# A recommender tower: the last 256 samples' layers in two rounds of 128, the last gram in quarters between other work

**Profile.** How to read it: one execution, slowest core, us unless ns; L and a number is a source line. 1 busy time by engine, 2 the same in 40 slices (tenths; PEclk the granted TensorE clock), 3 DMA queues, 4 the chain that set the end, 5 groups by cost and what they waited for, 6 DMA issues and landing times.

```text
span 377.8 us, 14152 instructions
## 1 busy us (share of the span) xinstructions
PE 350.1 (93%) x6288; PEld 314.6 (83%) x6288; DVE 256.8 (68%) x732; ACT 133.8 (35%) x215; POOL 245.6 (65%) x260
## 2 busy tenths in 40 slices
PE   0786988999999999999999999999999999999987
PEld 0775887998799878997899888998889887998765
DVE  2999898922999069970999349980899429990220
ACT  2798122423124342313422234213432244313322
POOL 5777777777777777777777776776767666730000
PEclk9998999999999999999999999999999999999999
DMA  6974522232212322232222322223222311210000
GB/s 228 409 275 132 196 59 54 57 120 58 59 50 57 121 57 67 72 97 80 57 55 56 120 52 53 77 51 121 52 51 57 113 52 46 57 28 3 3 2 0
DMA packets 14013, 31.72 MB, mean 84 GB/s; under 512 B 5389, under 2 KB 6413, under 8 KB 13954
## 3 DMA queue, kind: packets, MB, share of 16 engines
q0 software_dynamic: 8192, 16.79, 16.8%
q1 hardware_dynamic: 5762, 14.04, 10.3%
HBM read 30.81 MB, written 0.01 MB: 82 GB/s over the span
## 4 chain that ended last, share of the span: by engine, by line
PE 81%; DVE 5%; ACT 5%; issue 4%; DMA 3%; SPq 1%; ACTq 0%
PE flip_ps L382 36%; PE gram_ps L404 13%; PE mlp_ps L430 11%; PE flip_ps L362 9%; PE mlp_ps L439 7%; DVE marks L582 5%; PE mlp_ps L432 4%; DMA feats<-small_rows 2%; ACT marks L696 2%; ACT hi L708 1%; PE pairs_ps L415 1%; ACT feats L629 1%; DMA emb<-tbl,idx 1%; PE mlp_ps L449 1%; DVE pair_dots L568 0%
## 5 line engine op out<-in xcount | busy, mean ns | idle before, releaser
L344 POOL DMA_INDIRECT emb<-tbl,idx x256 | 245.4, 958 | 88.4 <-issue 57.9
L582 DVE TENSOR_SCALAR marks<-id_cols,row_no 125x256 fp32r<-125x256 int16 x672 | 206.8, 384 | 1.9 <-PE flip_ps L382 1.9
L382 PE MATMUL flip_ps<-marks,hi 125*128 125x256 f32 x688 | 169.1, 287 | 13.6 <-DVE marks L582 13.5
L382 PE MATMUL flip_ps<-marks,lo 125*128 125x256 f32 x688 | 165.7, 283 | 0.4 <-issue 0.4
L382 PEld LDWEIGHTS flip_ps<-marks,hi 125*128 125x128 f32 x688 | 131.5, 191 | 17.4 <-issue 14.7
L382 PEld LDWEIGHTS flip_ps<-marks,lo 125*128 125x128 f32 x688 | 131.6, 191 | 0.0
L560 DVE STREAM_TRANSPOSE dots<-gram_ps 128x864 f32<-128x864 f32 (+1 forms) x32 | 25.3, 826 | 95.5 <-PE gram_ps L404 94.5
L629 ACT COPY feats<-flip_ps 128x512 f32<-128x512 f32 x40 | 33.2, 830 | 118.9 <-PE flip_ps L382 116.4
L404 PEld LDWEIGHTS gram_ps<-feats 128*27 128x27 f32 x4096 | 44.4, 104 | 23.8 <-issue 20.2
L546 ACT COPY feats<-flip_ps 128x512 f32<-128x512 f32 x64 | 45.0, 725 | 44.1 <-PE flip_ps L362 44.0
L404 PE MATMUL gram_ps<-feats 128*27 128x27 f32 x4096 | 53.5, 192 | 5.8 <-issue 5.2
(11 more groups left out here) (25 smaller groups left out, 65.9 us busy)
## 6 DMA issues: line engine op xcount, KB each, us to landing
emb<-tbl,idx POOLq DMA_INDIRECT x256
id_cols<-ids_in_pairs SPq DMA_DIRECT2D x6, 640.0 KB
feats<-small_rows SPq DMA_DIRECT2D x5, 512.0 KB, 7.2
id_cols<-ids_in_pairs SPq DMA_DIRECT2D x4, 256.0 KB, 6.0
dense_sb<-dense_columns SPq DMA_DIRECT2D x4, 256.0 KB, 8.9
w1p_sb<-w_pairs SPq DMA_DIRECT2D x1, 702.0 KB
hT<-small_rows SPq DMA_DIRECT2D x1, 640.0 KB, 13.0
w1p_sb<-small_rows SPq DMA_DIRECT2D x1, 640.0 KB, 14.2
```

Of the source, the lines that this page charges most:

```text
L344: nc.gpsimd.indirect_dma_start(emb[:, v, (f - 1) * P:f * P], None, tables[order[f - 1]][:, :], bass.IndirectOffsetOnAxis(ap=idx[:, t, orde ...
L382: last = nc.tensor.matmul(flip_ps[:, m % FLIP_BANKS, 2 * (s % 2):2 * (s % 2) + 2, :], part[s][0:R[s], half * x + c, :], marks[0:R[s], MARK ...
L582: last = nc.vector.tensor_scalar(marks[0:R[s], MARKS_AT[h] + c, :], id_cols[0:R[s], s, :], row_no[0:R[s], s, half * x + c:half * x + c + 1 ...
```

**Old kernel.**

| What | Value |
|---|---|
| Time, median of 3 runs | 380.93 us (380.86 to 381.18) |
| The profiled execution: time, span | 379.74 us, 377.8 us |
| TensorE (PE) busy, share of the span | 350.1 us, 93% |
| VectorE (DVE) busy | 256.8 us, 68% |
| ScalarE (ACT) busy | 133.8 us, 35% |
| GpSimd (POOL) busy | 245.6 us, 65% |
| Chain that ended last: PE, DVE, ACT, issue | 81%, 5%, 5%, 4% |
| Granted TensorE clock, mean | 0.995 of full speed |

**Reference program.**

```python
e = jnp.stack([tbl_0[ids[:, 0]], ..., tbl_25[ids[:, 25]]], axis=1)     # 2048 x 26 x 128
combined = jnp.concatenate([dense[:, None, :], e], axis=1)            # 2048 x 27 x 128
inter = jnp.einsum('bfd,bgd->bfg', combined, combined)[:, I, J]        # I, J: the 351 pairs above the diagonal
z = jnp.concatenate([dense, inter], axis=1)
h = jnp.concatenate([z, dense], axis=1)                               # 607 columns
h = jnp.maximum(h @ W_top1 + b_top1, 0.0)                             # 512
h = jnp.maximum(h @ W_top2 + b_top2, 0.0)                             # 256
y = h @ W_top3                                                        # 1
```

**Patch.** The last pair's network is done in two rounds. Round 7 does the first 128 samples (quads 0 and 1, tile 14) and round 8 the other 128 (quads 2 and 3, tile 15), each with all six steps and the third layer, so that each of their products has 128 columns in place of 256. The first round asks only for tile 14 in `xT`. The quarters of the gram of tile 15 stand one by one between `layer`, `pair_rows` and `third_layer` of the pair before, and `pair_rows` of tile 15 comes after the fifth step of round 7. The output buffer gets two halves, with a semaphore each. The text of all other pairs is the same in effect.

```diff
+        rounds = pairs + 1
+        def pair_of(r):
+            return min(r, pairs - 1)
+        def quads_of(r):
+            return range(QUADS) if r < pairs - 1 else range(QUADS // 2) if r == pairs - 1 else range(QUADS // 2, QUADS)
...
-            def layer(i, q):
-                bank = mlp_ps[:, q % 2, 0:2 * P]
+            def layer(r, q):
+                i, quads = pair_of(r), quads_of(r)
+                of, tiles_of = slice(Y * quads.start, Y * quads.stop), slice(quads.start // 2, quads.stop // 2)
+                bank = mlp_ps[:, q % 2, of]
                 if q == 0:
-                    pe.wait_ge(s_xT, 2 * i + 2)
+                    pe.wait_ge(s_xT, 2 * i + tiles_of.stop)
...
             layer(last - 1, H1C)
-            for part in range(PIECES):
-                gram(tiles - 1, part)
-                if part == 1:
-                    pair_rows(tiles - 2)
+            gram(tiles - 1, 0)
+            pair_rows(tiles - 2)
+            gram(tiles - 1, 1)
             layer(last - 1, H1C + 1)
-            pair_rows(tiles - 1)
+            gram(tiles - 1, 2)
             third_layer(last - 1)
+            gram(tiles - 1, 3)
             for q in range(H1C + H2C):
                 layer(last, q)
+                if q == H1C:
+                    pair_rows(tiles - 1)
             third_layer(last)
+            for q in range(H1C + H2C):
+                layer(last + 1, q)
+            third_layer(last + 1)
...
             keep_pairs(tiles - 2)
             activate(pairs - 2, range(H1C + 1, H1C + H2C))
+            keep_y(pairs - 2)
+            activate(pairs - 1, range(H1C + 1))
             keep_pairs(tiles - 1)
-            keep_y(pairs - 2)
-            activate(pairs - 1, range(H1C + H2C))
+            activate(pairs - 1, range(H1C + 1, H1C + H2C))
             keep_y(pairs - 1)
+            activate(pairs, range(H1C + H2C))
+            keep_y(pairs)
```

More of the change, by code:

```diff
@@ L117, in tower @@
         hT = sb("hT", [P, H1C + H2C, 2 * P])
-        y_sb = sb("y_sb", [P, Y])
+        y_sb = sb("y_sb", [P, 2, Y])
         h1T, h2T = hT[:, 0:H1C, :], hT[:, H1C:H1C + H2C, :]
@@ L173, in tower @@
         s_act = sem("mlp_activations")
-        s_out = sem("out_stored")
+        s_out = [sem(f"out_stored_{b}") for b in range(2)]
         block = ctx.enter_context(nc.Block())
@@ L280, in load_dense, with store @@
                              ).then_inc(s_dense[i // 2 % 2], 16)
[L282 to L286, removed]
+            def store(r):
+                i, quads = pair_of(r), quads_of(r)
+                sp.wait_ge(s_act, STEPS * (r + 1))
+                sp.dma_start(out[2 * P * i + Y * quads.start:2 * P * i + Y * quads.stop, :].rearrange(
+                    "(j n) o -> j (n o)", n=Y),
+                    bass.AP(tensor=y_sb, offset=2 * Y * QUAD * quads.start + Y * (r % 2),
+                            ap=[[2 * Y * QUAD, len(quads)], [1, Y]])).then_inc(s_out[r % 2], 16)
             sp.dma_start(idx[:, 0, :], ids_by_sample[:, 0, :]).then_inc(s_idx[0], 16)
@@ L325, in _ @@
                     load_dense(i + 1, 2)
-            store(pairs - 2)
-            store(pairs - 1)
-            sp.wait_ge(s_out, 16 * pairs)
+            for r in range(pairs - 2, rounds):
+                store(r)
+            for b in range(2):
+                sp.wait_ge(s_out[b], 16 * len(range(b, rounds, 2)))
         @block.gpsimd
@@ L417, in pair_rows @@
                 last.then_inc(s_pairs, 1)
-            def layer(i, q):
-                bank = mlp_ps[:, q % 2, 0:2 * P]
+            def layer(r, q):
+                i, quads = pair_of(r), quads_of(r)
+                of, tiles_of = slice(Y * quads.start, Y * quads.stop), slice(quads.start // 2, quads.stop // 2)
+                bank = mlp_ps[:, q % 2, of]
                 if q == 0:
-                    pe.wait_ge(s_xT, 2 * i + 2)
-                if q != 1 and (i or q):
-                    pe.wait_ge(s_act, STEPS * i + max(q - 1, 0))
+                    pe.wait_ge(s_xT, 2 * i + tiles_of.stop)
+                if q != 1 and (r or q):
+                    pe.wait_ge(s_act, STEPS * r + max(q - 1, 0))
                 if q < H1C:
@@ L430, in layer @@
                         nc.tensor.matmul(bank, w1p_sb[0:CHUNK, c, q * P:(q + 1) * P],
-                                         xT[0:CHUNK, c, :, :], start=(c == 0), stop=False)
+                                         xT[0:CHUNK, c, tiles_of, :], start=(c == 0), stop=False)
                     last = nc.tensor.matmul(bank, w1d_sb[:, q * P:(q + 1) * P],
-                                            dense_sb[:, i % DENSE_PAIRS, :], start=False, stop=True)
+                                            dense_sb[:, i % DENSE_PAIRS, of], start=False, stop=True)
                 else:
@@ L436, in layer, with third_layer @@
                         if q == H1C:
-                            pe.wait_ge(s_act, STEPS * i + c + 1)
+                            pe.wait_ge(s_act, STEPS * r + c + 1)
                         last = nc.tensor.matmul(bank, w2_sb[:, c, (q - H1C) * P:(q - H1C + 1) * P],
-                                                h1T[:, c, :], start=(c == 0), stop=(c == H1C - 1))
+                                                h1T[:, c, of], start=(c == 0), stop=(c == H1C - 1))
                 last.then_inc(s_mm, 1)
-            def third_layer(i):
+            def third_layer(r):
                 for c in range(H2C):
-                    pe.wait_ge(s_act, STEPS * i + H1C + c + 1)
-                    for j in range(QUADS):
+                    pe.wait_ge(s_act, STEPS * r + H1C + c + 1)
+                    for j in quads_of(r):
                         last = nc.tensor.matmul(mlp_ps[QUAD * j:QUAD * j + 1, 0, 0:Y], w3_sb[:, c:c + 1],
@@ L649, in keep_pairs, with activate, keep_y @@
                 nc.scalar.copy(xT[0:CHUNK, :, t % 2, :], pairs_ps[0:CHUNK, :, :]).then_inc(s_xT, 1)
-            def activate(i, chunks):
+            def activate(r, chunks):
+                of = slice(Y * quads_of(r).start, Y * quads_of(r).stop)
                 for q in chunks:
-                    act.wait_ge(s_mm, STEPS * i + q + 1)
+                    act.wait_ge(s_mm, STEPS * r + q + 1)
                     h, b, c = (h1T, b1_sb, q) if q < H1C else (h2T, b2_sb, q - H1C)
-                    nc.scalar.activation(h[:, c, :], mlp_ps[:, q % 2, 0:2 * P], ACT.Relu,
+                    nc.scalar.activation(h[:, c, of], mlp_ps[:, q % 2, of], ACT.Relu,
                                          bias=b[:, c:c + 1]).then_inc(s_act, 1)
[L659 to L664, removed]
+            def keep_y(r):
+                act.wait_ge(s_mm, STEPS * (r + 1))
+                if r >= 2:
+                    act.wait_ge(s_out[r % 2], 16 * (r // 2))
+                nc.scalar.copy(y_sb[:, r % 2, :], mlp_ps[:, 0, 0:Y]).then_inc(s_act, 1)
             def keep_lookups(i, groups):
```

**Predicted.** TensorE was taken to set the end of the last 20 us; 2.65 us of idle gaps less 1.0 for a hand-off and some tenths gave 1.6 to 2.0, so 1.8 off 380.93: 379.1 us, between 377.8 and 381.2.

**Outcome.** The edit saved 0.53% of the run time.

The changed kernel took 380.85 us (378.71 to 383.18, 22 runs), the kernel before beside it 383.08 us (379.80 to 385.52, 22 runs). The two medians are 2.23 us apart. The ratio of the times is 0.9947, with a 95% interval of 0.9923 to 0.9970: about 2.0 us less (1.1 to 2.9).

A forecast was written before the change was run, and what follows sets the result against it.

The forecast's parts named there:

- a sum over the last stretch alone: Last 20 us: 2.65 us of gaps less 1.0 for the hand-off and some tenths, 1.6 to 2.0 us off.
- The gaps to be won: TensorE's idle time in the old tail: three gaps of 1.61, 0.55 and 0.49 us, together 2.65 us.
- The waits of 0.55 us for the layout of tile 15 and of 0.49 us for a copy: TensorE's waits before the last layers; five steps of the first round were to fill both.
- The stop of 1.61 us: TensorE issues nothing inside the gram of tile 15; most of this gap was expected to go with quarters between other work.
- That halving the products costs about nothing: Last pair's layers: 0.217 us per 256-column product against 0.11 per 128-column one with fresh weights, so no added time.
- The forecast's rival: Weight loads not hidden under 128 columns: 96 products take 3.8 us more, ending at 382.7 us; slower by over 0.2% had 0.14.
- The hand-off between the rounds: Last activation, third layer and copy of y with nothing beside them: 1.1 us at the old end, perhaps 1.0 here.

The follow-up runs named there:

- that of the second: The changed kernel, unchanged, timed again beside the kernel before: 379.99 us against 382.38, ratio 0.9944 (0.9914 to 0.9974).

**Why the prediction was right, and where it was too generous.**

**The main cause.** In the last gram, where TensorE stopped issuing for 1.6 to 1.8 us although nothing in the profile held it, it now stops for only 0.1 to 0.3 us, since the quarters of that gram no longer follow each other. On average over the traces the stop became 1.55 us shorter and the last stretch, from the pair before's fifth step to the last copy of y, 1.14 us (20.49 to 19.35); all the rest of the stretch together became 0.4 us longer. With the quarters put in a row again, behind the turning of tile 14 and the sixth step, the stop was 1.96 us, the last stretch 20.5 us, and the time that of the kernel before (ratio 0.9997). The waits of 1.04 us that the two rounds fill are more than used up by what the rounds cost (1.13 us for a hand-off and 0.64 us in the products).

**The direction and the size of the time held, the size partly by luck**: 1.8 us off was forecast, 2.0 was measured (1.1 to 2.9). The forecast was a sum over the last stretch alone, of 1.6 to 2.0 us, and that stretch became only 1.1 us shorter. The other 0.9 us lies outside what was summed. The time itself was forecast as 379.1 us from a kernel before at 380.93; that kernel took 383.08 us in the runs beside the changed one, which took 380.85.

**The gaps to be won, 2.65 us in all: nearly right.** The waits of 0.55 us for the layout of tile 15 and of 0.49 us for a copy went away, as the layers of the first 128 samples now run under that layout. The stop of 1.61 us went to 0.27 in the first trace. That is 2.38 of the 2.65 us.

**That halving the products costs about nothing: mis-sized.** In two rounds of 128 samples the layers' products are twice as many and half as long, 96 of 128 columns in place of 48 of 256. In steady steps a product of 128 columns took 0.112 us (0.89 us for 8), where 0.11 had been forecast from the turning's 0.33 us for three. The Trainium skill, "TensorE: Matmul & The Clock Gate", section "LDWEIGHTS (loading the stationary operand)", gives the time of a load in ns as its columns over 1.2; an estimate from that is 107 ns for 128 columns, and the trace's 0.112 us a product, each with its load, agrees. The forecast's rival, by which the loads would not hide and a product take 0.15 us, did not come about (by its own figures it would have ended at 382.9 us and not at the 382.7 written). But the first step of a round took 1.08 and 1.13 us in place of 0.89, and the second layer 0.91 to 0.95 for 8. Together the 96 products took 11.27 us, where the 48 long ones took 10.63: 0.64 more, a term that the forecast had at nothing.

**The hand-off between the rounds, 1.0 us: nearly right**, 1.13 us measured for the last activation, the third layer and the copy of y, with nothing beside them.

**The balance of the last stretch in the first trace of either kernel**: 2.38 us of idle time won, 0.27 by the turning of tile 15 (0.60 us at its old place, 0.33 between the layers) and 0.13 at the end; 1.13 lost by the hand-off, 0.64 by the products and 0.08 in small pieces. That makes 0.93 us.

**That the parts add up by themselves: they do not.** The forecast summed the gains of the two rounds and of the weave (the quarters of the last gram between other work) as if each stood alone. With the two rounds and the old order of the gram the stretch became 0.9 us longer (21.37 against 20.49): the stop was 1.27 us, and the third layer's hand-off of the pair before stood uncovered for 1.27 us. With the weave and one round of 256 samples it became 3.6 us longer (24.04), since TensorE waited 2.47 us for the layout and then had a granted clock of 0.50 for the first step of the layers and part of the second.

**What the forecast did not have:** the time fell by some 0.9 us more than the stretch did. Over all executions with listed spans (34 of the changed kernel, 41 of the kernel before) the mean time differs by 1.82 us. Of this 0.26 us lies outside the span between the first and the last instruction. It comes from 14 of the 41 executions, whose times are 2.3 to 3.4 us longer than their spans and not 1.9 to 2.1. The two other kernels with two rounds had at most 1.98 us in all 20 executions, and the weave alone, which has the old single output buffer, 2.7 to 2.9 us in 3 of 10. So this part goes with the rounds; whether with their second output buffer, its semaphores or the smaller last store was not run.

The span differs by 1.56 us, which is some 0.4 us more than the last stretch does by the traces. The kernel before had a mean clock of 0.987 or below in 9 of 41 executions and the changed kernel in none of 34. No trace shows where the clock fell in those executions. In the five traces of the two kernels (mean clock 0.991 to 0.996) it fell near 33 us, near 148 us, or at both, and never in the last stretch, though the two traces of the kernel before have the stop and the waits there. With the changed kernel's quarters put in a row, which brings the stop and no waits, 3 of 10 executions were at 0.987 or below; with the rounds alone, where the stop was 1.27 us, none of 10. So the cause of this part stays open. Chance is not ruled out either: the 1.14 us of the last stretch lie at the edge of the interval of the first timing (1.1 to 2.9) and inside that of the second (1.0 to 3.3).

**What to carry to other kernels.**

Look for "issue" pieces in the chain where very short instructions follow each other, as the gram's did here for over a microsecond, and try long products between them. When work is split so that it fits under a wait, count the new hand-off and the start of each part: here they took 1.77 us where the filled waits gave 1.04. Two changes of order that lean on each other have to be judged together, as either of these alone made the kernel slower.

**What the runs showed of the hardware.**

**In every trace the stop ended 2.3 to 3.0 us after a block of instructions had moved.** The queue "instruction" moved 50 packets and 0.82 MB in the changed kernel, 16.4 KB each. The rows of bytes moved (GB/s, 40 slices of 0.25 us from 355 to 365 us) show each as a 66. Here are, in this order, the kernel before, the changed one, and the changed one with its quarters put in a row:

```profile
GB/s 0 0 0 0 0 0 0 0 66 0 0 0 0 0 0 0 0 0 0 0 0 0 0 66 0 0 0 0 0 0 0 0 0 0 0 0 0 0 0 0
```

```profile
GB/s 0 0 0 0 0 0 0 0 0 0 0 0 0 0 0 0 0 0 0 0 0 0 66 0 0 0 0 0 0 0 0 0 0 0 0 0 0 66 0 3
```

```profile
GB/s 0 0 0 0 0 0 0 0 0 0 0 0 0 0 0 0 0 0 0 0 66 0 0 0 0 3 1 0 0 0 0 0 0 0 66 0 0 0 0 0
```

The last blocks ahead of the stops moved at 357.0, 360.5 and 360.0 us (starts of the slices), and TensorE went on at 359.64, 363.26 and 362.51 us: 2.6, 2.8 and 2.5 us later. In the other five traces it was 2.3 to 3.0 us, whether the stop lasted 0.1 or 1.8 us. Two quarters of the gram pass in 1.34 us (twice 0.67), in about half that time.

The Trainium skill, "Advanced Engine Details and Errata", section "ISA Cache", gives cache lines of 16 KB, which hold 256 instructions; the packets of 16.4 KB agree with the line. Two quarters are 256 products and loads by the timeline (64 of each in a quarter), so by an estimate from these figures two quarters in a row use up a line in about half the time that passes here between a block's move and the end of the stop. That the stop is this wait for instructions is argued from these times; what was run is only that quarters in a row bring it. Where the blocks begin and end within the gram was not varied.

**A stop of the same kind stands in another gram of every trace**, near 60 us, where three quarters of the gram of tile 1 follow each other with only a turning between. It lasted 1.0 to 2.4 us in the eight traces and lies on the chain that ended last. In the changed kernel's first trace (timeline):

```profile
60.72 0.41 PE L417 MATMUL gram_ps<-feats 128*27 128x27 f32 x27 [1.44 <-issue]
```

Other work between those quarters is the next thing to try; it was not run.

**The granted clock fell behind waits of some 2.5 us, though not behind each.** With the weave and one round of 256 samples TensorE waited 2.47 us, to 366.03 us. The granted clock was 1.00 up to 366.2 us and 0.50 from 366.4 us, when the turning's three products were running, and it was 1.00 again before 373.5 us. This cost more than the wait: eight products of the first step and six of the second took 2.93, 0.85 and 2.25 us, which take 1.53, 0.43 and 1.30 us in the kernel before, 2.77 us more in all. Near 147 us a wait for gathered rows lasted 2.65 us in the changed kernel's first trace, 2.59 us in the second of the kernel before and 2.61 us in that of the two rounds with the old order of the gram: in the first two the clock fell to 0.50 right behind it, in the third it stayed at 1.00.
